# Attention's transfer queue: weight sums first in each step, then q pieces, maxima, and the next heads' k pieces last

### What does this kernel compute?

```python
h = tok(x)                                   # embedding and positions
qkv = layernorm(h) @ w_qkv
q, k, v = split(qkv, 3)                      # each B x S x 12 x 16
score  = einsum('binh,bjnh->bijn', q, k) * W ** -0.5
weight = softmax(score, axis=2)              # over j
out    = einsum('bijn,bjnh->binh', weight, k)
h = h + out.reshape(B, S, W) @ w_out
h = h + ffn(layernorm(h))                    # experts and spectrum
```

### What does the change do?

In each step of the loop on the SyncE queue the weight sums of the step before come first, then the q pieces, then the maxima of the next step, and then, in every fourth step, the k pieces of the next group. The wait on the scores ahead of the q load is gone; the weight sums wait for a copy that comes after those scores. The helpers stay as they were.

```diff
                 for i in range(STEPS):
                     if i > 0:
+                        invert_sums(sp, i - 1)
                         if i + 3 < STEPS:
-                            sp.wait_ge(scored, i * TURN)
                             load_q(sp, i + 3)
-                        if i % QC == 0 and i // QC + 1 < NG:
-                            load_k(sp, i // QC + 1)
-                        invert_sums(sp, i - 1)
                     if i + 1 < STEPS:
                         turn_max(sp, i + 1)
+                    if i > 0 and i % QC == 0 and i // QC + 1 < NG:
+                        load_k(sp, i // QC + 1)
                 sp.wait_ge(sums_zeroed, 48)
                 sp.wait_ge(weights_in, 16 * 7)
```

### What does the profiler show before the change?

The page is one execution under the profiler, slowest core; times in us unless marked ns, Lnnn a source line. Parts: engine busy times, 40 slices in busy tenths (PEclk is TensorE's granted clock), DMA queues, the critical chain, the costliest instruction groups (busy, mean ns, idle before and its releaser), DMA issues. The chain is left out here.

```text
span 1825.6 us, 30920 instructions
## 1 busy us (share of the span) xinstructions
PE 1615.7 (89%) x9702; PEld 724.5 (40%) x9703; DVE 1289.8 (71%) x2120; ACT 1100.9 (60%) x2031; POOL 395.8 (22%) x629
## 2 busy tenths in 40 slices
PE   6795599979997999799989999997946989999992
PEld 2241122212221222122212222223944989999992
DVE  4868699968996999699969999941557455444462
ACT  2240288868885888588868888886328434444440
POOL 7401001110011001100110011000000555555561
PEclk9995699999998999899989999998958999999996
DMA  4164200030103100310030000000440222222225
GB/s 135 57 147 92 72 14 13 14 48 13 14 14 47 14 14 13 48 14 13 13 48 14 13 14 14 5 5 21 130 146 16 33 31 39 37 38 39 37 37 151
DMA packets 129927, 76.51 MB, mean 42 GB/s; under 512 B 72257, under 2 KB 121073, under 8 KB 129825
## 3 DMA queue, kind: packets, MB, share of 16 engines
q1 hardware_dynamic: 112354, 57.77, 14.2%
q0 software_dynamic: 17472, 17.42, 5.8%
HBM read 48.20 MB, written 26.44 MB: 41 GB/s over the span
## 5 line engine op out<-in xcount | busy, mean ns | idle before, releaser
L689 DVE TENSOR_REDUCE part_max<-ps_sweep 128x2 f32<-128x1024 f32 x768 | 902.2, 1220 | 115.2 <-PE ps_sweep L608 111.7
L675 ACT ACTIVATE probs<-ps_score 128x512 f32<-128x512 f32 x1482 | 782.6, 595 | 285.8 <-PE ps_score L598 285.4
L598 PE MATMUL ps_score<-q_pieces,k_pieces 112*128 112x512 bf16 x1482 | 454.4, 389 | 13.2 <-DMA q_pieces<-neg_max_parts 13.2
L620 PE MATMUL ps_out<-probs,v_group 128*32 128x512 f32 x3072 | 413.5, 610 | 0.6 <-ACT probs L675 0.6
L608 PE MATMUL ps_sweep<-k_pieces,q_pieces 48*128 48x512 bf16 x1536 | 256.2, 403 | 65.6 <-DVE part_max L689 61.3
L598 PEld LDWEIGHTS ps_score<-q_pieces,k_pieces 112*128 112x128 bf16 x1482 | 98.8, 97 | 419.6 <-ACT probs L675 351.6
L608 PEld LDWEIGHTS ps_sweep<-k_pieces,q_pieces 48*128 48x128 bf16 x1536 | 73.5, 93 | 291.3 <-issue 156.2
L1370 ACT ACTIVATE mixed_all<-ps_h 128x768 f32 (+1 forms) x71 | 57.6, 811 | 210.9 <-PE ps_h L1279 210.9
L1278 PE MATMUL ps_h<-e_x_t_a,mixed_all 128*128 128x128 f32 x852 | 167.7, 278 | 2.6 <-DVE e_x_t_b L1391 1.8
L1279 PE MATMUL ps_h<-e_x_t_b,mixed_all 65*128 65x128 f32 x852 | 166.6, 277 | 0.0
L1287 PE MATMUL ps_y<-w_all,mixed_all 128*128 x852 | 155.1, 332 | 11.6 <-issue 9.1
(11 more groups left out here) (258 smaller groups left out, 1274.5 us busy)
## 6 DMA issues: line engine op xcount, KB each, us to landing
qk_parts<-qk_parts_sb SPq DMA_DIRECT2D x24, 384.0 KB, 3.0
k_pieces<-qk_parts SPq DMA_DIRECT2D x72, 128.0 KB, 6.2
q_pieces<-qk_parts SPq DMA_DIRECT2D x288, 32.0 KB, 1.9
w_all<-in_w_dram SPq DMA_DIRECT2D x8, 576.0 KB, 8.2
expert_sums<-zero_rows SPq DMA_DIRECT2D x1, 3072.0 KB, 11.1
x_rows<-x SPq DMA_DIRECT2D x8, 384.0 KB, 2.6
w_a<-in_w_dram SPq DMA_DIRECT2D x8, 384.0 KB
f_sums<-expert_sums SPq DMA_DIRECT2D x8, 384.0 KB, 6.4
```

The lines of the kernel that those rows point to most:

```text
L598: nc.tensor.matmul(banks[score_bank(u)], k6[0:KR, (i // QC) % 2, h, kt * P:(kt + 1) * P], q6[0:KR, i % 4, h, :], start=True, stop=True).th ...
L620: ins = nc.tensor.matmul(ps_out[32 * h:32 * (h + 1), :], vcur[:, kt, h, :], probs[:, kt % 2, h, :], start=(kt == 0), stop=(kt == KT - 1))
L675: nc.scalar.activation(probs[:, kt % 2, h, :], banks[score_bank(u)], ACT.Exp, scale=SCALE).then_inc(exped, 1)
L689: nc.vector.tensor_reduce(part_max[:, h0:h0 + 2, t, c], ps_sweep[n][:], AX.X, ALU.max).then_inc(reduced, 1)
```

### How fast was the old version?

| what | value |
|---|---|
| time, median of 3 runs | 1838.6 us (1827.82 to 1839.73) |
| profiled execution, its time and its span | 1827.37 us, 1825.6 us |
| TensorE, VectorE, ScalarE, GpSimd busy | 89%, 71%, 60%, 22% of the span |
| idle of VectorE before the inversion, all steps | 64.0 us in 5 waits |
| four steps with a load of k pieces, from one start of the q load to the next | 53.79, 54.37, 54.74, 53.05 us |
| a step without one | 41.98 us |
| read back of the maxima: issue to landing | 1.6 us (median) |
| write of the maxima's pieces: issue to landing | 1.6 us (median), 3.0 us (longest) |
| from the issue of the read back (509.94 us) to the first score of the next step (518.74 us) | 8.80 us |
| within it: first operation of the cut on GpSimd, first issue of the pieces, last issue ends | 511.56, 513.48, 514.98 us |
| load of the q pieces, from its first issue to the queue's next issue | 6.9 to 8.3 us |

### What happened to the run time?

Run time went down by 1.0%.

The changed kernel took 1823.74 us (median of 6 runs, 1807.68 to 1861.05) against 1836.12 us before (6 runs, 1827.25 to 1839.73). The ratio to the kernel before is 0.9898, with a 95% interval of 0.9851 to 0.9945: about 1% faster, half of the 2.1% that was forecast. Two of the six runs of the changed kernel, at 1860.74 and 1861.05 us, were in a slower state of the chip and are left out of the ratio, which is why it is not the quotient of the two medians; the profiled execution, at 1831.23 us, is the longest of the other four.

The account below looks back on a forecast made before the run. Attention was taken as bound by the loop of TensorE and ScalarE. 1838.6 - 48 (k steps) + 8 (q loads) + 4 (shared transfers) gave about 1802 us; with the profiled execution leaning lower, 1800 us was predicted, range 1782 to 1818.

Parts of the forecast that it names:

- faster by over 1%: Whole kernel: the outcome given a chance of 0.92, against 0.06 for within 1% and 0.02 for slower by over 1%.
- The gain: Four attention steps with a k load: sums sent early end VectorE's wait, so their 48 us excess should go nearly whole.
- the burst beside the maxima's write: Four k steps: the write of the maxima's pieces shares the transfer engines with the k load, perhaps 1 us each.
- The plain steps: Twenty steps loading q: maxima leave 2.2 to 3.5 us later, mostly within slack; 0.4 us each on average, 8 us.
- The other side: Twenty q-load steps: without slack for the maxima, 3.5 us each, 70 us against 48, ending near 1861 us; slower: 0.02.

### Why was the prediction right in direction and wrong in size?

**The main cause.** Four steps in attention, called k steps here, load k pieces. Before, that load stood ahead of the weight sums, and VectorE, which works in order, waited 9.7 to 10.1 us for them in each of the four. The change removed those waits and put the k load, a burst of 1.5 MB, right behind the read back of the maxima. There it collides with the small write of the maxima's pieces: the row maxima of the next step, cut on GpSimd and written into the q buffer by GpSimd's queue, without which TensorE cannot start that step. In the first k step the write landed 7.9 to 8.1 us after its issue (5.9 to 8.1 us in the four), and TensorE's first weight load of the next step waited 8.96 us for it. With the k load alone held until the write was done, the write landed 1.6 us after its issue and the wait was 0.95 us. So the k steps went only from 53 to 55 us down to 50 to 53 us, and the kernel came out at 0.9898 of before, half of the gain forecast. That puts it at the edge of the forecast's range of 1782 to 1818 us: 0.9898 of the 1836.12 us before is 1817 us, and the median of all six runs is 1823.74 us. The most likely outcome by the forecast, faster by over 1%, was met by a hair, which is luck: the interval of the gain is 0.5% to 1.5%.

**The gain: right.** The forecast put the loss in the four k steps at 48 us, all of it to be had. It is, though not with this change: with the k load in two halves and the q pieces moved behind the maxima, every step but the first takes 42.0 to 42.1 us, attention (from the first store of the maxima to the last) is 48.8 us shorter than before and the kernel takes 1783.35 us, 0.9711 of before.

**The step that failed: the burst beside the maxima's write.** The forecast allowed "perhaps 1 us each" for the write of the maxima's pieces sharing the transfer engines with the k load, 4 us in all. The four k steps together lasted 36.9 us more than four plain ones (52.7 + 50.5 + 49.7 + 51.9 against 4 x 41.98). The term was short by some 33 us, which is most of the 41.0 us that lie between the changed attention stage (1004.7 us) and that of the run just named, with nothing in the way (963.7 us). Of those 36.9 us, 26.4 are waits of the matmuls for the pieces; after the first of these waits TensorE's granted clock stood at 0.50 for some 5 us, and that step has 2.67 us more busy time than a plain one, for which the forecast had no term. The forecast gave no reason for its 1 us. The longest landing before, 3.0 us, could not show the cost: before, no k load was in flight when the pieces were written. How long one lasts could be read from the queue before, from its issue at 387.15 us to the next issue at 400.98.

**The plain steps: about right.** For the q load in the queue's gap the forecast charged 8 us over twenty steps. Outside the k steps the changed kernel loses 4.1 us (41.0 - 36.9) against the run in which nothing is in the way. But the q load costs more than that, because it spends the slack that would have paid for the collision: with the k load alone moved behind the maxima, and q in front as before, the pieces land just as late (6.6 to 8.9 us in the four k steps), yet these steps last 48.0 to 49.4 us, 26.2 us more than four plain ones instead of 36.9, and attention is 13.1 us shorter than with the whole change. A half burst behind the maxima costs under 1 us a step when they leave on time, and 3 to 7 us when the q load goes first.

**What each part is worth.** The k load moved alone: 1808.05 us, 0.9877 of before. The weight sums moved alone: one run of 1852.77 us, since the maxima then wait behind the k load and TensorE waits 13.4 to 15.3 us for their pieces in each k step. Putting the sums first gained nothing that these runs show; once the k load is out of their way they are early enough in either place: with the k load alone moved, VectorE waits for them only at the end of attention. The whole change with the k load in halves took 1835.26 us, 0.9972 of before: the matmuls' waits for the pieces came to 25.6 us in eight steps instead of 26.4 us in four. With the k load held until the write was done, one run took 1822.79 us: the collision was gone, but the burst reached into the next step, where VectorE waited 3.98 us for the weight sums.

**The other side.** The way to a slower kernel, the maxima without slack costing up to 70 us, did not come about: after the first two, the plain steps of the changed kernel lasted 41.5 to 42.9 us until the last q load, against 41.98 us.

**How the write was held up.** In the first k step the packets of the write were worked on late. It was issued at 430.73 us, its first packet started at 435.52, 4.8 us later, and its last one ended at 439.15, together with the last of the k load at 439.13. With the k load held, the first packet started 1.1 us after the issue and the last ended at 432.90, 2.2 us after it. By the Trainium skill, "DMA: Bandwidth & Descriptors", section "Queues, rings and completion order", each transfer engine takes turns between the queues and drains a whole packet of one before it switches to another. Whether that makes 4.8 us no run here shows: the 4 KB transfers into which the trace divides the k load take about 0.5 us each, so the write came behind some ten of them on an engine (an estimate), and how many of them make one such packet the trace does not tell. The same section of the Trainium skill says, of transfers that SyncE or ScalarE issues, that the increment of a semaphore lands only after all earlier writes of that engine, across its queues. That explains little of this write: its data themselves were late, and it landed 0.7 us after its last packet, against 0.4 us with the k load held (1.4 us in the first k step with the k load alone moved). Whether the write waited for its turn at the engines or came late to its queue stays open.

**Open.** The measured 1% is about 19 us, the shortening of attention in the one profiled execution 7.8 us. That execution is longer than the changed kernel's median, and its part ahead of attention was 8.8 us longer than before, in unchanged code. Each kernel has one trace, so how far the collision varies from run to run is not known; within the one trace the four waits range from 5.4 to 8.1 us. Whether halving the k load is needed at all once the q load stands behind the maxima was not tried.

### What carries over to other kernels?

Before moving a large load to "after" a small transfer, look at what follows that transfer on other queues: here the burst delayed the small write that was issued while it was in flight, and the write to ask about is the last link of the chain that starts the next step. Slack is one account: two moves that each fit into it can together overdraw it, so sum up the delays on the same chain before calling either free. Put the load that nobody waits for (here q) behind the small chain and not ahead of it: with the k load in halves this one move took attention from 1013.4 to 966.6 us. Between the chain and the burst it serves as a spacer as well, which here was worth 2.9 us more, read from one execution each.

### What did the runs show of the hardware?

A write of 4 KB that takes 1.6 us alone took 3.4 to 5.2 us beside a half burst and 5.9 to 8.9 us beside the whole one, in all steps of the runs where the burst came right behind the read back. Its first packet started 4.8 us after its issue while packets of the burst took the whole time of the 16 transfer engines (a share of 102.8% in that stretch), and 1.1 us after it without the burst. Half the bytes did not take half the time: the twelve k transfers held the queue 14.2 us (413.85 to 428.03), six of them 8.8 us (414.08 to 422.91).

The stage ahead of attention, the same code in all kernels, took either 192 to 194 us or 202 to 204 us to the first store of the maxima in the eight profiled executions (194.14, 202.98, 202.94, 192.54, 202.29, 192.33, 203.54, 194.20). What sets it is not known, but some 10 us of it can come and go in a comparison of single runs.
